# New orders of h, x and W work on four engines in the first three pairs of a float32 LoRA residual kernel

**Trace summary.** One profiled execution on the slowest core, in us unless ns is written; L12 is line 12 of the kernel. 1 busy time (PEld: TensorE's weight loads), 2 busy tenths in 40 slices (PEclk: granted clock), 3 DMA queues, 4 the chain that ended last, 5 costly groups with the idle time before them and its releaser, 6 DMA issues.

```text
span 731.0 us, 14674 instructions
## 1 busy us (share of the span) xinstructions
PE 716.8 (98%) x4170; PEld 641.9 (88%) x4170; DVE 549.5 (75%) x1014; ACT 356.6 (49%) x1175; POOL 156.1 (21%) x111
## 2 busy tenths in 40 slices
PE   5999999999999999999999999999999999999997
PEld 4988999889999889999889999889999889999886
DVE  5989788777788777788777788777788777788752
ACT  3466554554444554443554443554444454444443
POOL 5300132221122221122221122221122221122210
PEclk9999999999999999999999999999999999999999
DMA  9957677755667655667655667655567655667441
GB/s 203 173 162 229 211 210 213 210 168 166 160 181 205 196 168 167 158 181 206 197 168 166 159 183 204 196 170 166 158 183 205 198 168 165 158 183 204 145 130 58
DMA packets 124006, 130.33 MB, mean 178 GB/s; under 512 B 13393, under 2 KB 107602, under 8 KB 123986
## 3 DMA queue, kind: packets, MB, share of 16 engines
q1 hardware_dynamic: 123986, 130.10, 63.2%
HBM read 79.70 MB, written 50.33 MB: 178 GB/s over the span
## 4 chain that ended last, share of the span: by engine, by line
PE 91%; SPq 3%; DVE 2%; ACT 2%; issue 1%; DMA 1%; DVEq 0%
PE prod L630 29%; PE right L630 25%; PE main L630 19%; PE edge L630 18%; DMA a_raw<-in_L_cond_lora_A_w 1%; SPq L240 1%; ACT h_stat L512 1%; DVE x_turned L827 1%; SPq L233 0%; SPq L255 0%; SPq L264 0%; DVE b_turned L877 0%; ACT h_stat L519 0%; DVE t L936 0%; ACT xh L482 0%
## 5 line engine op out<-in xcount | busy, mean ns | idle before, releaser
L630 PE MATMUL prod<-t,s 128*128 128x512 f32 x696 | 162.5, 389 | 0.0
L630 PEld LDWEIGHTS prod<-t,s 128*128 128x128 f32 x696 | 130.6, 188 | 27.2
L462 POOL TENSOR_TENSOR s<-xl,s 128x1024 fp32r<-128x1024 f32 x29 | 70.6, 2436 | 389.2 <-PE right L630 381.6
L630 PE MATMUL right<-wh,xh 128*128 128x512 f32 (+1 forms) x512 | 119.3, 384 | 1.3 <-ACT wh L525 0.9
L512 ACT CAST h_stat<-h_high 32x32 fp32r<-32x32 f32 x512 | 110.4, 216 | 7.2
L630 PEld LDWEIGHTS right<-wh,xh 128*128 128x128 f32 x512 | 92.7, 188 | 19.2 <-issue 1.3
L453 POOL TENSOR_TENSOR s<-xh 128x1024 fp32r<-128x1024 f32 x29 | 70.1, 2417 | 146.9 <-PE prod L630 93.7
L502 ACT COPY h_low<-edge 128x32 f32<-128x32 f32 x64 | 11.9, 185 | 145.8 <-PE edge L630 145.4
L630 PE MATMUL edge<-wh,xh 128*128 128x288 f32 (+1 forms) x512 | 78.8, 296 | 0.0
L827 DVE STREAM_TRANSPOSE x_turned<-x_raw 128x1024 f32<-128x1024 f32 x64 | 75.6, 1218 | 3.3 <-DMA x_raw<-in_x 3.3
L630 PE MATMUL main<-wh,xh 128*128 128x288 f32 (+1 forms) x512 | 77.6, 294 | 0.0
(11 more groups left out here) (90 smaller groups left out, 1061.1 us busy)
## 6 DMA issues: line engine op xcount, KB each, us to landing
x_raw<-in_x SPq DMA_DIRECT2D x256, 128.0 KB, 3.3
out<-res SPq DMA_DIRECT2D x64, 512.0 KB, 3.0
b_moving<-b_bounce SPq DMA_DIRECT2D x192, 128.0 KB, 3.1
b_bounce<-b_split SPq DMA_DIRECT2D x64, 256.0 KB, 2.3
a_raw<-in_L_cond_lora_A_w SPq DMA_DIRECT2D x128, 64.0 KB
b_raw<-in_L_cond_lora_B_w SPq DMA_DIRECT2D x128, 64.0 KB, 1.9
w_raw<-in_L_cond_base_weight SPq DMA_DIRECT2D x16, 128.0 KB, 4.0
w_raw<-in_L_cond_base_weight SPq DMA_DIRECT2D x8, 256.0 KB, 8.0
```

The costliest lines, as they stand in the source:

```text
L462: nc.gpsimd.tensor_tensor(s4[:, :, :], xl[:, 0].bitcast(F32), s2[:, :, :].bitcast(F32), ALU.subtract).then_inc(s4_ready, 1)
L630: return nc.tensor.matmul(bank, stationary, moving, start=first, stop=last, skip_group_check=True)
```

**Timings so far.**

- time, median of 3 runs: 731.72 us (731.61 to 732.21)
- profiled execution: its own time / its span: 732.86 us / 731.0 us
- granted TensorE clock: 1.00
- busy: TensorE / VectorE / ScalarE / GpSimd: 716.8 / 549.5 / 356.6 / 156.1 us

**Task.**

```python
# x (128, 64, 1024) float32, ids (128,), W (1024, 1024), bias (1024,)
# lora_A (32, 16, 1024), lora_B (32, 1024, 16)
result = einsum('bsd,od->bso', x, W) + bias
A, B   = lora_A[ids], lora_B[ids]
h      = einsum('bsd,brd->bsr', x, A)
result = result + einsum('bsr,bor->bso', h, B)
return x + result
```

**Change tried.** On GpSimd the identity adds of panels 2 and 3 move into the chain of operations on the ids. On ScalarE and VectorE the orders of the x, W, A and h operations change in pairs 0, 1 and 2. On TensorE the first four groups of the right half, each of three products of eight matmuls, are split and interleaved by product. No operation is added or taken away.

```diff
@@ gpsimd
             (ids_neg) ...
+            add_panel(2)
+            add_panel(3)
             pool.wait_ge(ids_step, 2)
...
             pool.wait_ge(ids_step, 4)
-            add_panel(2)
-            add_panel(3)
@@ scalar
             high_a(0, 0, True)
+            high_w(6)
             high_a(0, 1, True)
-            high_w(6)
             high_w(7)
...
             keep_second(0, 0)
-            high_x(2, 0, 0)
-            high_x(2, 0, 1)
             keep_h_low(1, 0)
             high_h(1, 0)
             keep_h_low(1, 1)
             spread_rest(1, 0)
+            high_x(2, 0, 0)
             high_h(1, 1)
             spread_rest(1, 1)
+            high_x(2, 0, 1)
@@ tensor: right_group(t, g) is split into its three products
+            def group_high(t, g):
+                cols, high = group_cols(g)
+                pe.wait_ge(xh_ready, t + 1)
                 pe.wait_ge(w_high_ready, 2 * g + 2)
                 for k in range(KT):
                     multiply(right[t][:, cols], xh[:, 0, t, k, :], wh[:, k, high], first=g == 0 and k == 0)
+            def group_x_low(t, g):
                 pe.wait_ge(xl_ready, t + 1)
                 for k in range(KT):
                     multiply(right[t][:, cols], xl[:, t, k, :], wh[:, k, high])
+            def group_w_low(t, g):
                 pe.wait_ge(w_ready, 2 * g + 2)
                 for k in range(KT):
                     mm = multiply(right[t][:, cols], xh[:, 0, t, k, :], wl2[:, k, cols])
...
-            pe.wait_ge(xh_ready, 1)
-            right_group(0, 0)
-            pe.wait_ge(xh_ready, 2)
-            right_group(1, 0)
-            right_group(0, 1)
-            right_group(1, 1)
+            group_high(0, 0)
+            group_x_low(0, 0)
+            group_high(1, 0)
+            group_w_low(0, 0)
+            group_w_low(1, 0)
+            group_high(0, 1)
+            group_high(1, 1)
+            group_x_low(0, 1)
+            group_x_low(1, 0)
+            group_x_low(1, 1)
+            group_w_low(0, 1)
+            group_w_low(1, 1)
@@ vector
             turn_w(0)
+            turn_w(1)
             low_x(0, 0, 0, True)
-            turn_w(1)
+            turn_x(0, 1, True)
             low_w(0)
             low_w(1)
-            turn_x(0, 1, True)
             turn_w(2)
+            turn_w(3)
             low_x(0, 0, 1, True)
-            turn_w(3)
...
             turn_a(0, 0, True)
+            turn_w(6)
             turn_a(0, 1, True)
-            turn_w(6)
             low_a(0, 0)
+            turn_w(7)
             low_a(0, 1)
-            turn_w(7)
...
             second_table(0)
+            turn_h(1, 0)
             turn_x(2, 0)
+            low_h(1, 0)
             turn_x(2, 1)
-            turn_h(1, 0)
+            turn_h(1, 1)
             second_table(1)
-            low_h(1, 0)
-            turn_h(1, 1)
+            low_h(1, 1)
             fourth_table(0)
-            low_h(1, 1)
...
             third_table(0)
+            turn_h(2, 0)
             third_table(1)
-            turn_h(2, 0)
```

More of the change, by code:

```diff
@@ L690, in plain_main, with group_cols @@
                 return low
-            def right_group(t, g):
-                cols = slice(2 * P * g, 2 * P * g + 2 * P)
-                high = slice(H2_AT + cols.start, H2_AT + cols.stop)
+            def group_cols(g):
+                return slice(2 * P * g, 2 * P * g + 2 * P), slice(H2_AT + 2 * P * g, H2_AT + 2 * P * g + 2 * P)
+            def group_high(t, g):
+                cols, high = group_cols(g)
+                pe.wait_ge(xh_ready, t + 1)
                 pe.wait_ge(w_high_ready, 2 * g + 2)
```

**Estimate beforehand.** TensorE was taken to bound the kernel, 716.8 us busy of a span of 731.0. The sum was 731.72 - 1.35 (h wait) - 0.4 (start) = 730.0 us, range 729.2 to 731.4 us.

**Outcome.** The edit hardly moved the run time (+0.44%).

The changed kernel takes 734.67 us (median of 9 runs, 734.35 to 738.32) against 732.19 us for the kernel before (9 runs, 731.61 to 732.58). By the medians it is slower by 2.5 us. The ratio is 1.0044, 95% interval 1.0031 to 1.0058; it is estimated from all the executions and is not the quotient of the two medians, which is 1.0034. Its profiled execution took 736.14 us, with a span of 734.3 us, and so lies 1.5 us above the median; the spans are compared here only stretch by stretch.

The account below looks back on a forecast made before the run.

Parts of the forecast that it names:

- From the fourth pair on no engine's order changes, so what the change can return is TensorE's idle time in the first three pairs.: Pairs 0 to 2: gain limited to TensorE's idle time, longest waits 6.6 us (x, stays), 1.4 (`h_stat`), 0.9 (W).
- So I take the whole 1.35 us as returned.: Pair 1, TensorE's wait for the h chain: chain comes forward by at least 2.17 us, so 1.35 us gained.
- The start: First W panels: TensorE's first real product about 0.75 us sooner, 0.4 us of it left at the right half's end.
- The part of the adds: GpSimd's adds into the second panel, 1.62 us against 0.87: 0.75 us put down to a VectorE subtract beside them.
- The other side: Ids some 3 us later; TensorE waits for A (pair 0), x (pair 1): 2.5 us lost, 732.9 us; chance 0.08.

**Why the prediction was wrong: two new waits, and a gain that other engines held.**

The forecast was 730.0 us, 1.75 us faster than the kernel before; measured were 734.67 against 732.19, 2.5 us slower.

**The main cause** of the loss is two of the reordered lines. VectorE's sum and transpose for h of pair 2 now stand between the two halves of the third table, and the ids on GpSimd are now finished behind the adds of two more panels of W. With both put back, and all else of the change kept, the kernel took 732.91 us, ratio 1.0004 (0.9995 to 1.0013) to the kernel before. Put back one at a time, the first gave back 0.87 us and the second 0.70, each at the edge of the noise. Moved alone in the kernel before, the first line cost 2.1 us (734.30 against 732.17); the ids were not moved alone. The traces agree on the first line: from its first product of pair 2 to the low products of pair 3 TensorE took 31.34 us in the kernel before, 33.05, 33.07 and 33.09 in the three kernels that have the line, and 31.28 with only this line put back. So by the traces it is the larger part, about 1.7 of the 2.5 us. The share of the ids is less sure: with the first line put back already, putting the ids back as well took the time from 733.80 to 732.91 us, the ratio from 1.0022 (1.0011 to 1.0032) to 1.0004.

**"From the fourth pair on no engine's order changes, so what the change can return is TensorE's idle time in the first three pairs."** This step failed first. It counts only what can come back, and an earlier place in an engine's program is also a new wait for everything behind it. VectorE's sum waits for TensorE's product for h of pair 2, and the second half of the table, 2.25 us, now stands behind that sum and ahead of the rest of h. From the copy of TensorE's product to the small subtract that ends VectorE's part of h it took 5.17 us where before it took 3.11. TensorE waited for it 0.32 us in pair 2 and, through GpSimd's 2.40 us subtraction, ScalarE's copies and VectorE's first sum, 0.95 us in pair 3, some 15 us after the moved line ran (83.07 to 98.73). How long VectorE stood idle did not matter: it was 2.92 us here, 1.62 with the line alone moved and 0.87 with the ids put back, and in all three the 5.17 or 5.18 us and TensorE's two waits were the same. The prediction has no term for this line.

The rule beside it: the Trainium skill, SBUF — State Buffer, "Who interferes with whom", says that a VectorE instruction with two inputs in SBUF contends with a GpSimd instruction that reads SBUF, that the port pair they share is an exclusive lock, and that the order of issue decides who is blocked. The trace agrees: the small subtract took 1.80 us beside GpSimd's subtraction, 1.47 in the kernel before, and 0.21 to 0.25 with GpSimd idle, and GpSimd's four adds into the second panel fell from 1.62 to 0.88 us once VectorE's subtract no longer ran beside them. As the block was there before, it accounts for 0.33 us of the added 2.06.

**"So I take the whole 1.35 us as returned."** This was the wait of TensorE in pair 1 for the h chain. The mechanism was right: the chain ended at 59.37 instead of 63.01. The size was wrong, because a second releaser stood right behind the first. The same matmul reads `b_moving`, its rows of B, whose read back from DRAM was issued from 59.22 us on in the kernel before. With the h chain alone moved, TensorE still waited 0.79 us, now for that read, and the kernel took 731.75 against 732.17, 0.4 us that the interval of the ratio (0.9985 to 1.0003) does not separate from nothing, and that excludes the 1.35. The view of waits names only the last releaser, so it could not say how near the next one was.

**The second bound, which held any gain.** Where TensorE did run ahead in a trace, pair 3 took it back. With both costly lines put back it reached pair 3 0.46 us sooner and waited there 0.41 us for VectorE's first sum. That sum came at 95.89, and at 95.57 in the kernel before. VectorE has little to spare on the way there: in the kernel before it was busy 9.88 of the 10 us from 60 on and 9.49 of the next 10. So the lead that TensorE had won was, in that trace, slack against VectorE's chain. The times fit: the five executions of that kernel at full clock took 731.59 to 732.22 us, against 732.24, so even there the forecast gain of 1.75 us did not come.

**The start**, from which 0.4 us were to stay. The part of the adds was sized well: GpSimd's adds took 0.88 us instead of 1.62, and the first real product came 0.93 us sooner (0.75 forecast). Its wait for W did not shrink, 0.87 us after 0.90, as the filler products ahead of it also ended sooner. The twelve groups ended 0.18 us sooner where 0.4 were forecast, since the products that followed the fifth group waited 1.94 us at once for the fourth panel. At the first product of pair 1 TensorE was 0.60 us ahead. All of it went into a longer wait for `b_moving`: 2.10 us instead of 1.35 for h.

**The other side, as the prediction gave it:** late ids would delay the loads of A in pair 0 and x in pair 1, with 2.5 us lost. The lateness was there. The queue that issues the DMAs waited 2.6 us for the ids, where before it showed no such wait:

```profile
SPq L248 <- POOL ids_ok L439: 2.6, 1, 2.6
```

But TensorE waited for neither A nor x; the queue issues in order, and the delay came out in pair 1 at the read of `b_moving`. With the ids alone put back that read was issued from 58.23 instead of 59.62 and the wait for it was gone; the kernel took 733.97 us. The 732.9 us of this way lie nearer to the 734.67 measured than the forecast does, but by another path and without the larger cause. Its chance, 0.08, had no row for how much room the loads had.

**What the prediction did not price: the clock.** Behind the 2.10 us wait the granted clock fell to half, 1.2 GHz, from 65 to 67 us, and 24 matmuls took 4.36 us instead of 2.88. That is 1.48 us of this profiled execution, which took 736.14 us. The loss in the median does not need it: two of the nine executions had a mean granted clock of 1.000 and still took 734.40 and 734.55 us, at least 2.2 us over the kernel before. Of those at 0.995 to 0.998 four took 734.35 to 734.81 us and three 736.14 to 738.32, so a fall goes with a longer time only in some. What it costs at the end stays open, as no kernel isolated it.

**What to carry to other kernels.**

Before an operation is moved forward, look at when its input is ready, and not only at who waits for its output: an engine that runs in order passes an early wait on to everything behind it, here by way of GpSimd and ScalarE to TensorE some 15 us later. Ask as well what now stands between two steps of a chain that another engine waits for. Before a wait is counted as a gain, find the second latest input of the waiting instruction, and the next place where the engine that is sped up meets the ones that are not. Undoing single lines is cheap and decides such cases: one line moved alone cost 2.1 us.

**What the runs showed of the hardware that was not expected.**

The granted clock fell behind some waits of TensorE and not behind others. In the changed kernel it was 0.50 from 65 to 67 us behind the 2.10 us wait in pair 1, and stayed at 1.00 behind the 1.94 us wait of the start. With the line of pair 2 alone put back it was 0.50 already from 22 to 24 us, behind the 1.9 us wait of the start, and stayed at 1.00 behind the 1.1 us wait of pair 1. With the start put back as well it stayed at 1.00 behind a wait of 2.61 us in the execution traced, while other executions of that kernel had mean clocks of 0.995 and 0.998. So it differs between executions of one kernel.

A small VectorE operation can take seven times its time beside a GpSimd operation: on 32 columns it took 1.80 us after the change and 1.47 before, and 0.21 to 0.25 us with GpSimd idle. The trace shows the block as duration of the operation and not as idle time ahead of it.
